# A gated delta-rule attention with a post-norm FFN on one core: another order of the steps on every engine

**Profile.** The page is one execution under the profiler, slowest core; times in us unless marked ns, Lnnn a source line. Parts: engine busy times, 40 slices in busy tenths (PEclk is TensorE's granted clock), DMA queues, the critical chain, the costliest instruction groups (busy, mean ns, idle before and its releaser), DMA issues.

```text
span 3860.7 us, 133056 instructions
## 1 busy us (share of the span) xinstructions
PE 3530.8 (91%) x57164; PEld 2957.7 (77%) x57164; DVE 2846.8 (74%) x7252; ACT 2428.7 (63%) x7233; POOL 1012.8 (26%) x845
## 2 busy tenths in 40 slices
PE   4899999999999999999999998999999999999986
PEld 3677887777887777887777877778877778887775
DVE  7777777777877777877777766777777778777764
ACT  3566666666676665666656666666666666666652
POOL 0123231232322222331223222222312232322322
PEclk7899999999999999999999999999999999999998
DMA  3000000000000000000000000000000000000000
GB/s 95 12 11 19 18 18 14 13 19 13 18 18 13 19 13 13 18 18 14 13 13 18 18 13 15 13 17 18 18 14 13 13 19 18 18 14 18 14 11 6
DMA packets 52534, 67.08 MB, mean 17 GB/s; under 512 B 7656, under 2 KB 35176, under 8 KB 51944
## 3 DMA queue, kind: packets, MB, share of 16 engines
q1 hardware_dynamic: 51944, 58.56, 5.0%
HBM read 49.90 MB, written 8.65 MB: 15 GB/s over the span
## 4 chain that ended last, share of the span: by engine, by line
PE 86%; issue 7%; DVE 4%; POOL 1%; ACT 0%; DMA 0%; SPq 0%; POOLq 0%; DVEq 0%; ACTq 0%
PE bank L495 18%; PE bank L641 8%; PE bank L598 6%; PE bank L626 5%; PE bank L539 5%; PE bank L520 5%; PE bank L564 5%; PE bank L556 5%; PE bank L651 4%; PE bank L604 3%; PE bank L616 3%; PE bank L610 3%; PE bank L502 3%; PE bank L591 2%; PE bank L585 2%
## 5 line engine op out<-in xcount | busy, mean ns | idle before, releaser
L495 PE MATMUL bank<-xT,wq 128*128 128x262 f32 x3072 | 852.6, 403 | 11.5 <-issue 5.5
L907 DVE SCALAR_TENSOR_TENSOR qk<-bank,cw,qk 128x256 f32<-128x256 f32 x1536 | 639.1, 474 | 71.4 <-ACT qk L689 71.4
L495 PEld LDWEIGHTS bank<-xT,wq 128*128 128x128 f32 x3072 | 548.3, 195 | 102.3 <-issue 25.5
L345 POOL TENSOR_TENSOR qy<-qy,qm 128x704 f32<-128x704 f32 (+1 forms) x96 | 148.0, 1542 | 1675.4 <-DVE qm L343 1675.4
L907 DVE SCALAR_TENSOR_TENSOR vv<-bank,cw,vv 128x256 f32<-128x256 f32 x768 | 328.1, 476 | 52.6 <-ACT vv L689 49.0
L641 PE MATMUL bank<-wgu,xqT 128*128 128x352 f32 x1024 | 357.5, 472 | 4.0 <-DVE qk L907 1.3
L689 ACT ACTIVATE qk<-bank,cw 128x256 f32<-128x256 f32 x512 | 233.9, 469 | 200.6 <-PE bank L495 198.1
L736 ACT ACTIVATE bank<-bank 128x128 f32<-128x128 f32 x1024 | 273.9, 270 | 136.8 <-PE bank L502 136.8
L556 PE MATMUL bank<-XX,MK 32*32 32x32 f32 x16384 | 189.0, 196 | 129.5 <-issue 126.4
L556 PEld LDWEIGHTS bank<-XX,MK 32*32 32x32 f32 x16384 | 164.2, 106 | 177.0 <-issue 169.6
L598 PE MATMUL bank<-S,qk 128*128 128x128 f32 x2048 | 283.3, 285 | 9.1 <-issue 6.6
(11 more groups left out here) (165 smaller groups left out, 7890.3 us busy)
## 6 DMA issues: line engine op xcount, KB each, us to landing
E<-gate_rows SPq DMA_DIRECT2D x128, 256.0 KB, 3.3
xin<-in_L_attn_x_dram SPq DMA_DIRECT2D x32, 256.0 KB, 2.7
out_dram<-x SPq DMA_DIRECT2D x32, 256.0 KB, 2.1
wq<-in_L_attn_W_qkvz_dram SPq DMA_DIRECT2D x8, 512.0 KB, 7.1
wo<-in_L_attn_W_out_dram SPq DMA_DIRECT2D x1, 1024.0 KB, 8.0
gate_rows<-gT SPq DMA_DIRECT2D x32, 8.0 KB, 1.3
cst<-in_constants_dram SPq DMA_DIRECT2D x1, 464.0 KB, 3.3
hh<-in_L_ffn_w_gate_dram SPq DMA_DIRECT2D x2, 176.0 KB
```

Of the source, the lines that this page charges most:

```text
L495: last = pe.matmul(ps[:, 0:NB * (HALO + P)], wq[:, k, col:col + D], xT[:, par, k, :, :], start=(k == 0), stop=(k == CB - 1))
L907: dve.scalar_tensor_tensor(out=a, in0=src[:, :, k:k + P], scalar=cw[:, j, k:k + 1], in1=a, op0=ALU.mult, op1=ALU.add).then_inc(conv_tapped ...
```

**Starting point.**

| what | value |
|---|---|
| time, median of 3 runs | 3876.94 us (3875.76 to 3878.03) |
| profiled execution, own time | 3862.39 us |
| its span | 3860.7 us, 133056 instructions |
| TensorE matmul / weight load, busy | 3530.8 us (91%) / 2957.7 us (77%), 57164 instructions each |
| VectorE busy | 2846.8 us (74%) |
| ScalarE busy | 2428.7 us (63%) |
| GpSimd busy | 1012.8 us (26%) |
| chain that ended last | PE 86%, issue 7%, DVE 4%, POOL 1% |
| DMA queue q8, instructions | 450 packets, 7.37 MB |

**Task.**

```python
qkvz = x @ W_qkvz                                  # q, k, v, z for 8 heads of 128
q, k, v = silu(conv4(q, k, v))                     # causal depthwise convolution, 4 taps
beta, g = sigmoid(b), -exp(A_log) * softplus(a + dt_bias)
tri = tril((k_beta @ k.T) * decay, -1)
Tm  = solve_triangular(eye + tri, eye)             # one inverse for each chunk and head
v_new, k_cum = Tm @ v_beta, Tm @ (k_beta * exp(g))
# over the chunks: v_n = v_i - kc_i @ S; out = q_i*exp(g_i) @ S + attn @ v_n; S = S*exp(g_last) + k_i.T @ v_n
h = rmsnorm(out) * norm_weight * silu(z)
x = layernorm(x + h @ W_out)
x = layernorm(x + fp4(silu(fp4(x) @ fp4(w_gate).T) * (fp4(x) @ fp4(w_up).T)) @ fp4(w_down).T)
```

**Change tried.** The steps of every engine but SyncE, whose list stays, stand in another order, and most of TensorE's steps fill another PSUM bank. Some steps move to the neighbouring pass (for example, down.1 of TensorE's list stays two tiles behind while down.0 goes from -2 at the start of the list to -1 at its end). Operations, buffers and waits are the same. Between P.2 and XX.16 TensorE had 12 other steps (besides the weight steps wt, which run in one pass only) and now has 24: from gap to gap 1, 1, 2, 1, 4, 1, 2 before, and 3, 6, 4, 2, 4, 2, 3 after. Here are TensorE's list whole and the part of VectorE's list around the step "first".

```diff
@@ -79,43 +79,43 @@
 
 ORDER = {
     "PE": """
-        ds.1.0-1@2 sumsq.3.0@4 down.0-2@6 z.0.0@1 hq.1.0-2@0 conv.22@5 sumsq.3.1@6 hq.1.1-2@2 conv.23@4 ds.1.1-1@0
-        down.1-2@2 hT.1.0-1@3 wt.7@2 kk.0.0@7 kt.0.0@3 hT.1.1-1@2 kk.0.1@6 proj.1-1@4 z.0.1@7 kk.1.0@3 z.1.0@1 xT+1@0
-        kk.1.1@4 conv.0+1@5 wt.8@2 conv.1+1@7 z.1.1@6 conv.2+1@4 vt.0.0@3 ba+1@0 conv.3+1@6 ks.0.0@3 kq.0.0@1 P.2@0
-        qs.0.0@2 XX.2@0 conv.4+1@1 P.4@5 conv.5+1@0 qs.0.1@4 wt.9@7 XX.4@5 conv.6+1@2 P.8@4 kt.0.1@7 sumsq.0.0+1@6
-        conv.7+1@5 wt.10@7 vt.0.1@1 XX.8@4 wt.11@6 conv.8+1@1 P.16@3 conv.9+1@4 xq.0-1@0 XX.16@3 ks.0.1@7 gate.0.0-1@2
-        P32@0 conv.10+1@3 gate.0.1-1@4 X32.0@1 X32.1@0 up.0.0-1@2 P64.0@1 up.0.1-1@6 conv.11+1@7 X64.0@2 xq.1-1@6
-        kq.0.1@1 sumsq.0.1+1@2 y.0.0@0 y.0.1@5 conv.12+1@4 gsum+1@5 o.0.0@3 vt.1.0@2 ds.0.0@1 conv.13+1@0 vt.1.1@7
-        gate.1.0-1@5 wt.0+1@6 wt.1+1@7 o.0.1@3 conv.14+1@1 up.1.0-1@5 kt.1.0@6 gate.1.1-1@3 hq.0.0-1@6 sumsq.1.0+1@0
-        ks.1.0@4 hq.0.1-1@7 conv.15+1@3 up.1.1-1@2 wt.2+1@0 wt.3+1@2 qs.1.0@4 conv.16+1@5 sumsq.1.1+1@6 P64.1@0
-        conv.17+1@7 wt.4+1@5 qs.1.1@1 ks.1.1@4 ds.0.1@6 X64.1@2 hT.0.0@0 kt.1.1@3 conv.18+1@4 kq.1.0@7 hT.0.1@1
-        sumsq.2.0+1@0 conv.19+1@2 y.1.0@5 kq.1.1@7 proj.0@6 conv.20+1@3 wt.5+1@1 y.1.1@1 wt.6+1@1 conv.21+1@0 o.1.0@4
-        sumsq.2.1+1@5 o.1.1@7""",
+        hq.1.0-2@1 sumsq.3.0@6 z.0.0@0 hq.1.1-2@7 kk.0.0@4 kk.0.1@2 sumsq.3.1@6 wt.7@1 ds.1.1-1@1 conv.22@5 down.1-2@6
+        hT.1.0-1@3 conv.23@7 wt.8@1 hT.1.1-1@6 kk.1.0@3 proj.1-1@1 kk.1.1@0 z.0.1@6 z.1.0@2 xT+1@5 z.1.1@3 conv.0+1@5
+        P.2@0 conv.1+1@7 kq.0.0@1 ba+1@6 XX.2@0 conv.2+1@3 vt.0.0@2 vt.0.1@4 ks.0.0@6 wt.9@7 kt.0.0@5 conv.3+1@1 P.4@0
+        qs.0.0@4 kt.0.1@7 conv.4+1@6 qs.0.1@2 XX.4@3 conv.5+1@5 conv.6+1@3 P.8@1 xq.0-1@4 conv.7+1@2 xq.1-1@0
+        sumsq.0.0+1@1 XX.8@4 ks.0.1@7 conv.8+1@6 P.16@3 conv.9+1@2 gate.0.0-1@1 sumsq.0.1+1@3 XX.16@4 gate.0.1-1@7
+        kq.0.1@5 P32@1 up.0.0-1@0 X32.0@4 up.0.1-1@1 gate.1.0-1@5 P64.0@0 X32.1@1 X64.0@4 conv.10+1@0 conv.11+1@6
+        conv.12+1@7 wt.10@4 wt.11@5 gsum+1@2 y.0.0@3 conv.13+1@4 vt.1.0@1 y.0.1@0 conv.14+1@6 P64.1@3 wt.0+1@0
+        sumsq.1.0+1@2 ds.0.0@5 o.0.0@4 o.0.1@7 hq.0.0-1@3 qs.1.0@5 ks.1.0@1 conv.15+1@2 hq.0.1-1@0 vt.1.1@4 X64.1@3
+        conv.16+1@7 sumsq.1.1+1@0 up.1.0-1@4 up.1.1-1@6 conv.17+1@3 hT.0.0@2 wt.1+1@1 gate.1.1-1@5 conv.18+1@2 kq.1.0@1
+        conv.19+1@4 kt.1.0@7 wt.2+1@5 wt.3+1@1 hT.0.1@0 ds.0.1@5 kt.1.1@3 ks.1.1@1 proj.0@6 y.1.0@0 y.1.1@7 kq.1.1@5
+        sumsq.2.0+1@1 o.1.0@3 qs.1.1@0 conv.20+1@7 o.1.1@6 wt.4+1@0 wt.5+1@1 wt.6+1@6 sumsq.2.1+1@1 conv.21+1@3 ds.1.0@2
+        down.0-1@4""",
...
     "DVE": """
-        proj.0-1 scan.2 wq.7.1 o.1.0-1 o.1.1-1 ds.1.0-1 tap.10.0 wt.6 tap.10.1 norm.1-1 down.0-2 wq.8.0 tap.10.2
-        gated.1-1 wq.8.1 tap.11.0 norms tap.11.1 down.1-2 tap.11.2 ln2-2 scan.3 out-2 kk.0.0 wt.7 ds.1.1-1 kt.0.0
-        proj.1-1 wq.9.0 ln-1 x1-1 kk.0.1 wq.9.1 quant_x.0-1 kk.1.0 kk.1.1 tap.0.0+1 tap.0.1+1 egn quant_x.1-1 first
-        gates.0+1 tap.0.2+1 wt.8 kq.0.0 P.2 gates.1+1 tap.1.0+1 tap.1.1+1 tap.1.2+1 gates.2+1 XX.2 gates.3+1 P.4
...
+        wq.7.1 wt.6 tap.9.2 tap.10.0 o.1.1-1 scan.3 tap.10.1 wq.8.0 down.0-2 ds.1.0-1 wq.8.1 tap.10.2 norm.1-1 gated.1-1
+        norms ds.1.1-1 down.1-2 wt.7 kk.0.0 kk.0.1 ln2-2 kk.1.0 out-2 tap.11.0 proj.1-1 kk.1.1 tap.11.1 tap.11.2 first
+        wt.8 P.2 egn ln-1 tap.0.0+1 tap.0.1+1 x1-1 tap.0.2+1 gates.0+1 kq.0.0 quant_x.0-1 wq.9.0 quant_x.1-1 XX.2 wo
+        wt.9 ks.0.0 tap.1.0+1 tap.1.1+1 kt.0.0 quant_x.2-1 P.4 tap.1.2+1 quant_x.3-1 kt.0.1 gates.1+1 tap.2.0+1
+        tap.2.1+1 P.8 XX.4 gates.2+1 tap.3.0+1 tap.3.1+1 tap.2.2+1 XX.8 tap.3.2+1 gates.3+1 gates.4+1 P.16 tap.4.0+1
...
```

More of the change, by code:

```diff
@@ L92 @@
-        sumsq.2.0+1@0 conv.19+1@2 y.1.0@5 kq.1.1@7 proj.0@6 conv.20+1@3 wt.5+1@1 y.1.1@1 wt.6+1@1 conv.21+1@0 o.1.0@4
-        sumsq.2.1+1@5 o.1.1@7""",
-    "ACT": """
[L95 to L102, removed]
@@ L103 @@
-    "DVE": """
-        proj.0-1 scan.2 wq.7.1 o.1.0-1 o.1.1-1 ds.1.0-1 tap.10.0 wt.6 tap.10.1 norm.1-1 down.0-2 wq.8.0 tap.10.2
-        gated.1-1 wq.8.1 tap.11.0 norms tap.11.1 down.1-2 tap.11.2 ln2-2 scan.3 out-2 kk.0.0 wt.7 ds.1.1-1 kt.0.0
-        proj.1-1 wq.9.0 ln-1 x1-1 kk.0.1 wq.9.1 quant_x.0-1 kk.1.0 kk.1.1 tap.0.0+1 tap.0.1+1 egn quant_x.1-1 first
-        gates.0+1 tap.0.2+1 wt.8 kq.0.0 P.2 gates.1+1 tap.1.0+1 tap.1.1+1 tap.1.2+1 gates.2+1 XX.2 gates.3+1 P.4
[L108 to L115, removed]
@@ new lines @@
+        sumsq.2.0+1@1 o.1.0@3 qs.1.1@0 conv.20+1@7 o.1.1@6 wt.4+1@0 wt.5+1@1 wt.6+1@6 sumsq.2.1+1@1 conv.21+1@3 ds.1.0@2
+        down.0-1@4""",
+    "ACT": """
+        gexp+1 conv.2+1 XX.2 vt.0.0 conv.3+1 vt.0.1 silu.0+1 XX.4 silu.1+1 conv.4+1 qs.0.0 conv.5+1 qs.0.1 xq.0-1
+        conv.6+1 conv.7+1 sumsq.0.0+1 XX.8 conv.8+1 conv.9+1 xq.1-1 gate.0.0-1 XX.16 gate.0.1-1 P32 silu.2+1 X32.0 diag
+        P64.0 X32.1 X64.0 sumsq.0.1+1 conv.10+1 conv.11+1 gsum+1 y.0.0 conv.12+1 conv.13+1 silu.3+1 y.0.1 conv.14+1
+        gate.1.0-1 P64.1 vt.1.0 sumsq.1.0+1 hq.0.0-1 norm.0 hq.0.1-1 conv.15+1 vt.1.1 qs.1.0 X64.1 silu.4+1 sumsq.1.1+1
+        conv.16+1 conv.17+1 hT.0.0 decay.0+1 gate.1.1-1 hT.0.1 conv.18+1 decay.1+1 silu.5+1 y.1.0 conv.19+1 y.1.1
+        sumsq.2.0+1 silu.6+1 silu.7+1 qs.1.1 conv.20+1 decay.2+1 conv.21+1 sumsq.2.1+1 norm.1 hq.1.0-1 decay.3+1
+        sumsq.3.0+1 silu.8+1 hq.1.1-1 sumsq.3.1+1 silu.9+1 z.0.0+1 hT.1.0 conv.22+1 conv.23+1 hT.1.1 z.0.1+1 xT+2
+        z.1.0+1 z.1.1+1 conv.0+2 silu.10+1 conv.1+2 silu.11+1""",
@@ new lines @@
+    "DVE": """
+        wq.7.1 wt.6 tap.9.2 tap.10.0 o.1.1-1 scan.3 tap.10.1 wq.8.0 down.0-2 ds.1.0-1 wq.8.1 tap.10.2 norm.1-1 gated.1-1
[3 more added lines that the diff above has]
+        tap.2.1+1 P.8 XX.4 gates.2+1 tap.3.0+1 tap.3.1+1 tap.2.2+1 XX.8 tap.3.2+1 gates.3+1 gates.4+1 P.16 tap.4.0+1
+        gates.5+1 ks.0.1 tap.4.1+1 XX.16 up.0.0-1 kq.0.1 up.0.1-1 tap.4.2+1 quant_h.0.0-1 quant_h.0.1-1 wq.9.1
+        quant_h.0.2-1 wt.10 tap.5.0+1 quant_h.0.3-1 wq.0.0+1 tap.5.1+1 wq.0.1+1 wq.1.0+1 tap.5.2+1 tap.6.0+1 wq.1.1+1
+        tap.6.1+1 wt.11 tap.6.2+1 ds.0.0 wq.2.0+1 wt.0+1 scan.0+1 o.0.0 o.0.1 tap.7.0+1 norm.0 tap.7.1+1 scan.1+1
+        tap.7.2+1 gated.0 up.1.0-1 wq.2.1+1 ks.1.0 wt.1+1 tap.8.0+1 wq.3.0+1 wt.2+1 wq.3.1+1 tap.8.1+1 tap.8.2+1
+        wq.4.0+1 wt.3+1 wq.4.1+1 kq.1.0 kt.1.0 wq.5.0+1 up.1.1-1 ks.1.1 wq.5.1+1 kt.1.1 ds.0.1 quant_h.1.0-1 scan.2+1
+        wq.6.0+1 quant_h.1.1-1 proj.0 tap.9.0+1 quant_h.1.2-1 wt.4+1 quant_h.1.3-1 wt.5+1 kq.1.1 o.1.0 wq.6.1+1
+        tap.9.1+1 wq.7.0+1""",
@@ L116 @@
     "POOL": """
-        unit.0.1 unit.1.0 unit.1.1 quant_x.4-1 quant_h.0.4-1 ff.0 sel.0+1 quant_h.1.4-1 ff.1 ecc.0+1 sel.1+1 sel.2+1
-        rstd.1-1 ecc.1+1 unit.0.0+1 nk+1 rstd.0 sel.3+1 ecc.2+1 ecc.3+1""",
+        sel.0 sel.1 quant_h.1.4-2 sel.2 ff.1-1 ecc.0 sel.3 ecc.1 ecc.2 unit.0.0 unit.0.1 rstd.1-2 unit.1.0 ecc.3
+        unit.1.1 rstd.0-1 nk quant_x.4-1 quant_h.0.4-1 ff.0""",
     "SP": """
```

**Estimate beforehand.** The prediction took TensorE to be the bound, idle while waiting for instructions. A gain of 141 us less 16 us for new data waits left 125 us, giving 3,750 us, with a range of 3,685 to 3,850.

**Outcome.** New time over old: 0.9756, so faster.

The kernel after takes 3782.28 us (median of 4 runs, 3775.49 to 3794.71) against 3877.49 us: a ratio of 0.9756 with a 95% interval of 0.9729 to 0.9783, or 95 us less. The two traced executions stand 82 us apart (3862.39 and 3780.45 us).

What follows compares the result with a forecast made beforehand.

Steps and rivals of the forecast that it cites:

- What bounds it: TensorE, busy 91% of the span, bounds the kernel; its unexplained waits at the 32-wide steps, 211 us, are for instructions.
- The saving: Supply waits at the 32-wide steps fall from 6.6 to 2.2 us in each of 32 passes, gaining 141 us.
- The sizes of the stretch: From P.2 to XX.16, TensorE's own work rises from about 18 to about 27 us; the supply needs about 27 us.
- only the waits change: No work is removed: TensorE's work behind P.2 to XX.16 shrinks by as much as it grows inside.
- The other side: P.2 comes too early for VectorE's "first"; with its like 6 us of waits a pass, about 3,920 us; slower had chance 0.08.
- the give-back: New data waits of TensorE in each pass cost 0.5 us, 16 us in all.

**Why the prediction was right in its direction and mechanism, and where it missed.**

The main cause of the gain: in the 32-wide steps of the triangular inverse TensorE consumes 256 instructions in about 1.2 us, while no two packets of its instruction queue, 256 instructions each, start closer than 3.2 us. The new order puts twice as many long steps between these short ones, and 149 us of waiting for instructions (211.3 to 62.1 us) are gone. What shows it: with each 32-wide step written as half as many products of twice the columns, the old order lost all these waits (211.3 to 0.9 us) and 328 us of time, and the new order, with the same edit, was then 128 us slower than the old one instead of 95 us faster. Work added between the 32-wide steps of the old order cost 18 us, the same work elsewhere 118 us.

- **What bounds it.** The prediction said that TensorE is the bound and that its idle time is a wait for instructions, from 256 instructions between one wait and the next and 16.4 kB for a packet. This held, and the queue's packets add the end of the proof: each of the 187 waits ended 2.1 to 3.0 us after a packet had started. The Trainium skill, in "Runtime: NRT & Kernel Launch", section "Instruction fetch mechanics", says that an engine's instruction memory is refilled in blocks of 16 KiB, 256 instructions; the 16.4 kB a packet and the 256 instructions from wait to wait agree.
- **The saving.** Of 6.6 us of these waits in a pass it left 2.2 us, a gain of 141 us. Measured: 1.9 us are left, a gain of 149 us. It put what stays into the steps after XX.4, at two or three places. Two thirds are there (42 of 62 us); XX.2 and XX.4 keep 17 us, which it did not expect.
- **The sizes of the stretch.** It put TensorE's own work from P.2 to XX.16 at 18 us before and 27 us after. Averaged over the passes without the first and the last, TensorE is busy for 22.1 and 30.3 us there, and with its waits the stretch lasts 29.2 and 33.5 us. Both sizes were taken too low, and so was the supply's need of about 27 us, since the stretch before, which the supply bounds, took 29.2 us. The errors cancelled in the difference, and the closeness of 141 to 149 us owes something to that luck.
- **The term that was mis-sized: "only the waits change", with 0.5 us a pass, 16 us in all, given back to new data waits.** Work behind the stretch did shrink by as much as it grew inside, 8.1 us a pass (86.7 to 78.6 us busy). But the waits of TensorE outside the two lines grew by 71 us, over four times the 16 us, and 62 us of this has other engines as its releasers (within the passes some 1.7 us a pass instead of 0.5). That is the main reason why the time came out at 3782 us and not at 3750. With the supply relieved in both orders the whole price of the new one shows: some 3.7 us a pass and 128 us in all. It is not one wait but many short ones, and many are for PSUM banks and not for data. In the kernel after, the ds products wait for a bank that ScalarE's gate step empties (13.4 us, thirty times 0.45), the state products for one that ScalarE's vt empties (10.2 us), the FFN products and XX.4 for banks that VectorE's taps empty (9.1 and 7.0 us). With other banks for ten steps and the new order unchanged, the kernel took 0.9656 of the time before instead of 0.9756, about 39 us less, and these four waits were gone. The same banks with the instruction supply relieved took the price from 128 to about 75 us. What makes up those 75 us was not taken apart: 31.2 us stand in a new bank wait that this choice of banks made, and whether the 60 further table loads of ScalarE cost anything was not tested.
- **The other side.** The prediction's way to a slower kernel was that P.2 would come too early for VectorE's step "first", which prepares its input, at 6 us a pass with its like. That price did not come: in the pass looked at, "first" ends 0.6 us ahead of P.2, and over the run TensorE waited for it 1.5 us in all.
- **What it left out: the clock.** TensorE's granted clock stood at half (1.2 GHz) for 82 us between 200 and 3450 us of the kernel before, for 48 us of the kernel after, and for 0 to 14 us in the three kernels with half the instructions, which have no supply waits. So the slow stretches went with the waits for the most part. What the clock gave in the 95 us was not measured apart; TensorE's busy time, which holds it, fell by only 3.7 us.

The forecast was 3750 us, with a range of 3685 to 3850; the 3782.28 us lie within it, 32 us above the likeliest case. In the traces the sum is 149 us saved, 71 us given back and 4 us less busy time, 82 us; the medians lie 95 us apart, as the traced execution of the kernel before was 15 us shorter than its median. The missed term is the give-back, and the largest part of it that was found is the choice of banks, which the prediction did not look at.

**What to carry to other kernels.**

Where an engine's idle time has no releaser, count the instructions between one wait and the next, and lay the waits beside the instruction queue's packets: a constant number between them and a packet ahead of each point to the stream of instructions as the limit, and a run with fewer instructions tells. Then put long instructions between the short ones, or make fewer and wider instructions where the data allows it: the halved count took 328 us off the old order, the new order took off 95 us. Here the data did not allow it as tried, since the halved kernel gave every second unit its neighbour's left operand; its 328 us show what the supply and the count cost. A new order that fills such gaps is paid for with many small waits elsewhere, so the give-back deserves a term of its own: ask for each step that moved who emptied its bank last and how lately. Other banks for ten steps were worth 39 us here.

**What the runs showed of the hardware.**

- The instruction queue of TensorE brought one packet of 256 instructions at a time. A packet's own transfer took about 1.1 us (median, before and after), but no two packets started closer than 3.2 us, and TensorE went on 2.1 to 3.0 us after a packet's start. The Trainium skill ("Runtime: NRT & Kernel Launch", section "Instruction fetch mechanics") says that fetching is hidden because instructions are issued more slowly than the memory fills. Here the trace differs: 256 instructions of a 32-wide step run in 1.2 us, against 3.2 us for a packet. How many packets the engine holds ahead was not measured.
- A 32-wide step of 64 matmuls of 32 x 64 took 1.10 us, one of 128 matmuls of 32 x 32 with the same columns 1.29 us, where no wait interrupted it. Over the run the two lines of these steps were busy for 282.5 against 379.8 us, as waits and slow stretches of the clock lengthen the rows of the second.
- TensorE's granted clock fell to 0.5 (1.2 GHz) in stretches of 3.4 to 10.2 us in the middle of the run: 18 times in the kernel before, mostly between P.2 and XX.16 with its supply waits, 12 times in the kernel after, and never in the old order with half the instructions.
